# First message layer of a two-layer graph network: another order of each step on ScalarE and VectorE

**Profile.** How to read it: one execution, slowest core, us unless ns; L and a number is a source line. 1 busy time by engine, 2 the same in 40 slices (tenths; PEclk the granted TensorE clock), 3 DMA queues, 4 the chain that set the end, 5 groups by cost and what they waited for, 6 DMA issues and landing times. The chain is left out here.

```text
span 2399.5 us, 51705 instructions
## 1 busy us (share of the span) xinstructions
PE 2148.2 (90%) x13420; PEld 1932.2 (81%) x13420; DVE 1559.3 (65%) x3507; ACT 1052.5 (44%) x2562; POOL 1517.8 (63%) x1604
## 2 busy tenths in 40 slices
PE   7599999999999999999989969888989889989898
PEld 5488888888888888888879958777778778778787
DVE  5578888888888888888866644444444444544444
ACT  4366666766667666676656611111111111111111
POOL 4366666666666666666620067777777777777774
PEclk8799999999999999999999955656565655565655
DMA  9744444444444444444422233333333333333332
GB/s 301 254 126 138 137 135 136 136 139 136 136 135 136 139 136 136 135 136 139 135 83 75 78 78 83 81 83 83 84 83 82 83 83 83 83 82 83 83 83 51
DMA packets 204428, 276.52 MB, mean 115 GB/s; under 512 B 42716, under 2 KB 158334, under 8 KB 204372
## 3 DMA queue, kind: packets, MB, share of 16 engines
q0 software_dynamic: 64160, 158.63, 23.3%
q1 hardware_dynamic: 140212, 117.23, 17.3%
HBM read 247.73 MB, written 27.96 MB: 115 GB/s over the span
## 5 line engine op out<-in xcount | busy, mean ns | idle before, releaser
L1282 POOL DMA_INDIRECT gp<-p_t,ia x784 | 745.0, 950 | 405.3 <-issue 213.4
L485 POOL DMA_INDIRECT ga<-a_t,ia x784 | 745.1, 950 | 391.0 <-issue 243.2
L657 PE MATMUL psum<-wm_hi,h_hi 128*128 128x256 f32 x1568 | 459.4, 293 | 75.2 <-DVE m_lo L868 69.9
L1477 ACT COPY rowed<-psum 128x512 f32<-128x512 f32 x196 | 115.0, 587 | 858.8 <-PE psum L1389 858.8
L658 PE MATMUL psum<-wm_lo,h_hi 128*128 128x256 f32 x1568 | 438.6, 280 | 0.0
L659 PE MATMUL psum<-wm_hi,h_lo 128*128 128x256 f32 x1568 | 438.4, 280 | 0.0
L749 ACT ACTIVATE m_hi<-psum 128x512 fp32r<-128x512 f32 x392 | 234.8, 600 | 362.9 <-DVE psum L862 356.3
L657 PEld LDWEIGHTS psum<-wm_hi,h_hi 128*128 128x128 f32 x1568 | 295.0, 188 | 121.0 <-DVE m_lo L868 116.1
L1526 DVE TENSOR_TENSOR_SCAN sc<-pen,sc,psum 128x512 f32<-128x512 bf16 x196 | 250.6, 1279 | 199.1 <-PE psum L1380 198.0
L856 DVE SCALAR_TENSOR_TENSOR h_lo<-psum,h_hi 128x512 fp32r<-128x512 f32 x392 | 252.7, 686 | 194.6 <-ACT h_hi L743 182.1
L1398 PEld LDWEIGHTS psum<-pick,rowed 128*128 128x128 f32 x1568 | 343.2, 321 | 1.2 <-DVE pick L1534 0.7
(11 more groups left out here) (181 smaller groups left out, 3222.4 us busy)
## 6 DMA issues: line engine op xcount, KB each, us to landing
rel<-rel_t SPq DMA_DIRECT2D x196, 128.0 KB, 3.2
win<-bb_t SPq DMA_DIRECT2D x392, 64.0 KB
pen<-pen_t SPq DMA_DIRECT2D x196, 128.0 KB, 3.0
bb_t<-bb_s SPq DMA_DIRECT2D x10, 1280.0 KB, 6.9
ga<-a_t,ia POOLq DMA_INDIRECT x784
gp<-p_t,ia POOLq DMA_INDIRECT x784, 2.6
a_t<-a_s SPq DMA_DIRECT2D x10, 640.0 KB, 5.2
xb<-in_x SPq DMA_DIRECT2D x10, 320.0 KB, 7.1
```

What stands on the lines that cost most here:

```text
L485: pool.indirect_dma_start(ga[:, s, j, :], None, a_t, bass.IndirectOffsetOnAxis(ap=ia[:, s, j:j + 1], axis=0)).then_inc(s_g[s], 16)
L657: pe.matmul(out, h1_hi[:, q, k, here], wm2_hi[:, k, :], start=(jj == 0 and k == 0), stop=False)
L1282: pool.indirect_dma_start(gp[:, s, j, :], None, p_t, bass.IndirectOffsetOnAxis(ap=ia[:, s, j:j + 1], axis=0)).then_inc(s_g[s], 16)
```

**Starting point.**

| | before |
|---|---|
| median of 3 runs | 2402.62 us (2401.15 to 2405.14) |
| the profiled execution | 2401.34 us |
| its span | 2399.5 us |
| busy in the span: TensorE matmul / VectorE / ScalarE / GpSimd | 90% / 65% / 44% / 63% |
| busy from 200 to 1100 us (first layer): TensorE matmul / VectorE / ScalarE / GpSimd | 840.5 / 735.4 / 619.4 / 591.7 us |
| granted TensorE clock there, share of full speed | 1.00 |

**Reference program.**

```python
msg_in = jnp.concatenate([node_features[row], node_features[col]], axis=-1)
h = jax.nn.relu(msg_in @ Wm1 + bm1)                  # 128+128 -> 256
h = jax.nn.relu(h @ Wm2 + bm2)                       # 256 -> 256
messages = h @ Wm3 + bm3
agg = jax.ops.segment_sum(messages, col, num_segments=num_nodes)
# mean, node update, residual, layer norm; then a second layer with segment_max
```

**Patch.** On ScalarE a step now begins with the two ReLUs of tile t+1, then copies the gather's indices (moved from VectorE), and only then takes the distances of tile t; `choose` goes between the two second ReLUs instead of ahead of both. On VectorE a step begins with `add` (in odd steps; it was between the two bias additions) and `selection` (it was after the low part), and the two 512-wide instructions of the low part become one of 1024 over two PSUM banks, which waits for both high parts and counts two. The PSUM pairs are addressed as one tensor for this.

```diff
-            pre = [bank[0:2], bank[6:8]]
+            pre = [psum[:, 0:2, :], psum[:, 6:8, :]]
...
+                def next_rows(i, s):
+
+                    act.copy(ia[:, s, :], src[:, bass.ds((i * U + U + s) * G, G)]).then_inc(s_idx, 1)
+
...
-                            distance(t, s)
                             if not ends(i, s, 1):
                                 relu1_short(t + 1, (s + 1) % U)
+                                if not ends(i, s, U):
+                                    next_rows(i, s)
+                            distance(t, s)
+                            relu2_short(t, s, 0)
                             choose(t, s)
-                            for c in range(2):
-                                relu2_short(t, s, c)
+                            relu2_short(t, s, 1)
...
                     q = s % 2
-                    for h in range(2):
-                        dve.wait_ge(s_hi, 2 * t + h + 1)
-                        dve.scalar_tensor_tensor(h1_lo[:, q, h, :], pre[q][h][:, :], 0.0, h1_hi[:, q, h, :].bitcast(F32),
-                                                 ALU.max, ALU.subtract).then_inc(s_lo, 1)
+                    dve.wait_ge(s_hi, 2 * t + 2)
+                    dve.scalar_tensor_tensor(h1_lo[:, q, :, :], pre[q][:, :, :], 0.0, h1_hi[:, q, :, :].bitcast(F32),
+                                             ALU.max, ALU.subtract).then_inc(s_lo, 2)
...
+                            if s % 2 == 1 and not (isinstance(t, int) and t < 3):
+                                add(2 * i + (s - 3) // 2, s // 2 ^ 1)
+                            if not ends(i, s, 2):
+                                selection(i + (s + 2) // U, t + 2, (s + 2) % U)
                             if not ends(i, s, 1):
                                 low_part(t + 1, (s + 1) % U)
-                                if not ends(i, s, U):
-                                    dve.tensor_scalar(ia[:, s, :], src[:, bass.ds((i * U + U + s) * G, G)], 1.0, None,
-                                                      ALU.mult).then_inc(s_idx, 1)
...
-                            if not ends(i, s, 2):
-                                selection(i + (s + 2) // U, t + 2, (s + 2) % U)
                             add_bias(t, 0)
-                            if s % 2 == 1 and not (isinstance(t, int) and t < 3):
-                                add(2 * i + (s - 3) // 2, s // 2 ^ 1)
                             add_bias(t, 1)
                             message_low(t, s)
```

More of the change, by code:

```diff
@@ L581, in turned @@
                         at = H * part + P * h
-                        last = pe.matmul(banks[h][:, P * j:P * j + P], r[:, s, j, at:at + P], ident,
+                        last = pe.matmul(banks[:, h, P * j:P * j + P], r[:, s, j, at:at + P], ident,
                                          is_transpose=True, start=(start and j == 0), stop=(stop and j == G - 1))
@@ L641, in pre_short @@
                         at_least(pe, s_lo, 2 * t - 4 + h + 1)
-                        pe.matmul(pre[q][h][:, :], win[:, s, P * h:P * h + P], sel[:, q, :], start=True, stop=False)
+                        pe.matmul(pre[q][:, h, :], win[:, s, P * h:P * h + P], sel[:, q, :], start=True, stop=False)
                     pe.wait_ge(s_g[s], (t - s) * 16 + 64)
@@ L707, in relu1_long @@
                         act.wait_ge(s_pre, 2 * t + h + 1)
-                        act.activation(h1[:, q, h, :], pre[q][h][:, :], ACT.Relu).then_inc(s_h1, 1)
+                        act.activation(h1[:, q, h, :], pre[q][:, h, :], ACT.Relu).then_inc(s_h1, 1)
                 def relu2_long(t, s):
@@ L742, in relu1_short @@
                         act.wait_ge(s_pre, 2 * t + h + 1)
-                        act.activation(h1_hi[:, q, h, :], pre[q][h][:, :], ACT.Relu).then_inc(s_hi, 1)
+                        act.activation(h1_hi[:, q, h, :], pre[q][:, h, :], ACT.Relu).then_inc(s_hi, 1)
                 def relu2_short(t, s, c):
```

**Effect.** Faster: a run takes 3.7% less time than it did.

| | before | after |
|---|---|---|
| median | 2402.14 us (2401.15 to 2405.14) | 2313.81 us (2311.83 to 2318.12) |
| ratio, 95% interval | 1 | 0.9633 [0.9616, 0.9649] |
| span of the profiled execution | 2399.5 us | 2311.4 us |

What follows compares the result with a forecast made beforehand. The prediction took TensorE as nearly the limit, held up by a ring of VectorE and ScalarE. Of at most 96 us in 196 tiles (59.5 + 17 us in 156), it expected some 85%, 82 us: 2320 us, range 2296 to 2362.

Steps and rivals of the forecast that it cites:

- The time: Whole kernel: 2320 us, between 2296 and 2362; faster by over 0.2% at 0.92, within 0.2% at 0.04.
- The ring: First layer: four distances of 391 ns delay the next tile's ReLU; VectorE idles 143.1 us, 0.92 us a tile.
- What is given back: One-hot step of 720 ns ahead of the second message ReLU: VectorE waits there about 0.6 us a tile.
- The cap: TensorE, first layer: at most 59.5 us idle plus 17 us slower first matmuls, 77 us of 156 tiles, 96 of 196.
- The two rings are nearly equal.: First layer: VectorE's ring, about 5.2 us, is close to TensorE's own pace, so some 85%, 82 us, is won.
- The index copy: Leaving VectorE, it should spare GpSimd most of its 113.9 us of waiting, which sets no end by itself.
- The way to slower: ScalarE's one-hot step and the wide low part cost about 0.1 us a tile beyond the distances' gain: 2422 us; chance 0.04.

**Why the prediction was right on the time, and where its steps missed.**

The main cause: in the first layer one ring (a closed chain of waits) of VectorE and ScalarE sets the pace, and the change shortens it from 5.716 to 5.288 us a tile, 84 us in 196 tiles of the 88 us measured (2402.1 to 2313.8 us). Before, the ring ran: second ReLU, four distances, next tile's ReLU, low part, index copy and selection, bias addition (in odd tiles with the additions to the sums behind it), second ReLU. In it VectorE stood idle for the ReLU behind the distances, 0.92 us a tile. The change takes the distances, the next tile's ReLUs and the index copy out of the ring and puts the one-hot step in. Additions and selection stay in it, in the place where VectorE was idle. What is left is VectorE's own step: 4.65 us of work a tile (743.5 us in 160 tiles), 0.43 us of waiting for the later of the two second ReLUs and 0.17 us ahead of the additions make 5.25 of the 5.31 us that a tile took in that stretch. Single moves in the kernel before show it: the additions moved alone gained 61 us, the selection alone 83 us, the distances alone 127 us. The last of these left no wait of TensorE for VectorE, and a tile took 5.08 us, which is read as TensorE's own pace. So the ring that is left, 5.29 us, is still the limit: with 8 of the 24 second-layer matmuls of a tile left out, the kernel after took 2311.7 us, the same within the interval.

- The time. 2320 us was forecast, between 2296 and 2362; 2313.8 us were measured.
- The ring. The prediction named the wait of VectorE for the next tile's ReLU behind the distances (143.1 us in 900) as what the change takes away. That wait is gone from the trace after, and with the distances moved alone the kernel took 2274.0 us. That was right. Not foreseen was how little the move adds beside the other half. With ScalarE's old order put back (distances ahead of the next ReLUs, one-hot step ahead of both second ReLUs), the kernel after still took 2315.7 us: additions and selection then run inside that wait, and the one-hot step's old place gives back what the distances cost. With the one-hot step ahead in both kernels, moving the distances is worth 37 us (2315.7 to 2278.5 us), by itself in the kernel before 127 us. The parts of the change do not add up. They cut the same ring, and TensorE's 5.08 us is the floor: the distances alone gain 127 us, VectorE's half with the index copy 85 us, both together 122 us, and with the one-hot step's new place 88 us.
- What is given back. The prediction expected VectorE to wait about 0.6 us a tile for the second ReLU behind the one-hot step. It waits 68.5 us in 160 tiles, 0.43 us. The sum for VectorE's ring, 4.55 + 0.65 = 5.2 us, took 0.65 us for this wait, left out the 0.17 us a tile ahead of the additions, and had VectorE's work at 4.55 us, where 4.65 us were measured. These errors partly cancel. That the wait lies in the ring was right: with the one-hot step back ahead of both second ReLUs the kernel after took 2278.5 us, 35 us less.
- The cap, the step that failed. The prediction let TensorE win at most 96 us: idle time of its matmul row and the slower first matmul, (59.5 + 17) us of 156 tiles. With the distances moved alone the kernel gained 127 us, 0.63 us a tile, so the cap was a quarter too low. The matmul row hides part of a pause behind the modelled end of the last matmul: at 605.30 us of the kernel before, the weight load stood idle for 0.41 us and the matmul for 0.17 us. The row of the weight loads had the right size; this is from the list of waits of the kernel before, from 200 to 1100 us:

```profile
PEld psum L657 <- DVE m_lo L868: 96.5, 156, 1.0
```

  96.5 us in 156 tiles are 0.62 us a tile, or 121 us in 196, close to the 127 us. The Trainium skill, Perfetto Trace Analysis, section Identifying the Most-Contended Engine, says that the busy share of the matmuls is a poor measure of how near TensorE is to its limit, and that the busy share of the weight loads is a good one. The traces agree: from 200 us on the matmul row was busy for 840.5 of 900 us before and 839.4 of 850 us after, 93% and 99%, as if nothing were left, while the weight loads were busy for 781.1 of 900 us, 798.2 of 850 us, and with the distances moved alone 826.1 of 850 us: 87%, 94% and 97%.
- "The two rings are nearly equal." The prediction put VectorE's ring at 5.2 us and took TensorE's pace, at the cap, to be as long, and so counted on 85% of the cap. The ring is 5.29 us and TensorE's pace 5.08 us. Of 127 us that could be had, the change keeps 88 us. The cap too low and the loss too small (14 us for 39 us) partly cancelled in the sum: 82 us were forecast and 88 us measured. That the time came out nearer than its terms is luck.
- The index copy. GpSimd's wait for the indices fell from 113.9 us in 156 tiles to 47.4 us in 160. That the copy's new engine did this is not shown: with the distances moved alone and the copy left on VectorE, the wait fell as far, to 48.1 us from 200 to 1050 us. It was rightly said to set no end: that kernel is the fastest here, and the kernel after with ScalarE's old order had 2.4 us of this wait left and was no faster.
- The way to slower (one-hot step inside the ring, the wide low part waiting for both ReLUs, together more than the distances give) did not come. Both costs are real, though. The first is the 35 us of the one-hot step's place. The second shows only where the distances stand ahead of the ReLUs: with ScalarE's old order put back into the kernel after, the low part begins 1.17 us instead of 0.61 us after the first ReLU starts. In the kernel after, the ReLUs are done in time, and the low part has no idle time before it.

The wide low part and the move of the index copy were not run by themselves; what is said of them comes from the timelines.

**What to carry to other kernels.**

Where engines with in-order queues pass one tile around, follow one instruction from a tile to the next in the timeline and write down the ring: where no engine's own pace is longer, its length, not the busy share of any engine, is the time of a tile. An instruction that is not needed at once adds its time to the ring, and costs little in a wait next to it as long as it fits there, so try single moves first: here one line moved on ScalarE was worth more than the whole rearrangement, and a second move, of the one-hot step, took back 35 us. Whether TensorE is the limit shows when matmuls are left out; how far it is from its floor is read from its weight loads, not from its matmul row. To tell what one move is worth, compare two kernels that differ in it alone.

**What the runs showed of the hardware beyond that.**

- At the start of a step the additions to the sums, whose address comes from a register, wait with "issue" as the reason, in the timelines 0.33 to 0.36 us, in the kernel after 27.7 us in 80 times. Between the two bias additions they had no such idle time (the traces of before, and of the kernel with the selection alone moved). What the engine does in that time, the profile does not show.
- One low part of 1024 columns over two PSUM banks took 1213 ns; two of 512 took 1.29 us together, since the second starts 0.60 us after the first although each takes 686 ns. The wider instruction saves 0.07 us, about a tenth of one narrow instruction's time. The Trainium skill, VectorE: DVE Perf Modes, section The TRN2 errata, says that VectorE instructions with a source in SBUF, as one of the two sources is here, pay a cost between instructions, a large operand once and small ones each time. The 0.07 us saved agree with that in direction; that they are this cost is not shown by a run.
